# Adding the split products' terms high part first, with a later wait for the low part, and new step orders, in a two-layer cross-attention kernel

## Chip, cores and metric

One NeuronCore of one Trainium2 chip. The metric is the device time of one launch in microseconds (us); lower is better. The kernel before takes 5678.94 us, the median of three runs (5677.91 to 5679.73).

## What is computed

Two transformer blocks, one after the other, over 64 batches of 256 tokens of width 256, with a context of 120 tokens, 16 heads of width 16 and a hidden width of 1024. Cut to what matters:

```python
# block 0                                         # block 1 (ctx is normalised; mask on the scores)
x = x + mha(ln1(x), ln1(x), causal) @ wo          xq, c = ln(x), ln(context)
x = x + mha(ln2(x), ctx) @ wo                     x = x + softmax(mask(q @ k.T * s)) @ v @ proj_w + proj_b
x = x + relu(ln3(x) @ w1 + b1) @ w2 + b2          x = x + gelu(ln(x) @ fc1 + b1) @ fc2 + b2
```

## The kernel before

**Split products.** Each projection and each feed-forward product must be close to float32, but runs in TensorE's shorter format (fp32r). So each operand is kept as two tiles, a rounded high part (`hi`) and the rest (`lo`), and `product` (L891) adds three matmuls per 128 rows of contraction: high by high, low by high, high by low. With two tiles of contraction and two output halves a product is 12 matmuls. The operand that the kernel itself makes is split in two steps. ScalarE writes `hi` from the PSUM bank (L619, L622 with a bias, L603 with ReLU or GELU) and signals `f_ready`; VectorE subtracts `hi` from the bank and writes `lo` (L792, L795), and signals `lo_ready`. For the hidden layer ("up") ScalarE writes `hi` for both halves (L603), then the full value into a buffer (L611), and signals `f_ready` only then; VectorE subtracts (L790). L611 of one up waits until VectorE has read the buffer of the up before it in the same slot. A PSUM bank is free again once its readers are done.

**Waits.** `split_ready` (L907) makes a product wait for `lo_ready`, the last event of the split, ahead of its first matmul, in q, k, o_proj, up 0 and each down. v has no wait of its own, as its tokens are those of k or q.

**Slots, phases, order.** Two batches are in flight, one in each slot, half an iteration apart. A batch's work is a list of steps, cut in `phase1` and `phase2` (L190, L193, L200, L201). In each half turn one slot (A below, the one that is ahead) does its phase 2, and the other (b) its phase 1; then they change places. `merge` (L84) interleaves the two lists by the run lengths in `RUNS` (L77): so many steps of A, so many of b, and so on. All five engines go through this one merged order, each doing its part of every step, strictly in order (`in_both_slots`, L401). The order is written out by hand as numbers; nothing plans it at run time. Block 0 has 64 batches, thus 62 steady half turns, and block 1 the same. Each block also has a start, where both slots are filled one step after the other, and an end.

Steps by name: *max* (scores for the row maximum, reduced by VectorE, L813), *c* (the maxima transposed, L1001, and copied into the queries by ScalarE, L628), *scores* (L1016 and others, then exp on ScalarE, L651), *weighted* (probabilities by values, L1051), *heads* (ScalarE copy, L658), *turned* (transposes, L1061, then VectorE L818 and L820), *o_t* and *normal_t* (transposes ahead of a split, L936), *stats* and *normal* (layer norm, VectorE L760 to L780, GpSimd L574 for the root), *bias* (GpSimd, L582). The three ring banks of PSUM per slot are handed out in the order of the slot's steps (`take_bank`, L871): a step waits until the reader of the step three earlier in its slot is done.

TensorE's order in a half turn before, where it matters here (s, c: self and cross attention; numbers are the step's parts):

```
block 0  b max s1,0  b max s1,1  b max s1,2  A max c0,0 ... A weighted c1  A scores c2  A turned c0
         A scores c3  b scores s3  A weighted c2  A weighted c3  b weighted s2  b weighted s3
         A turned c1  A k s  A q s  b turned s1  A o_t c  b k c  b o_t s  A o_proj c  A v s  b v c
         b o_proj s  A normal_t ln3  A up 0  A up 1  A max s0,0  b normal_t ln2  A down 0
         A max s0,1  A up 2  A max s0,2  A down 1  A max s0,3  A up 3  b q c  A max s0,4  A down 2
         A max s0,5  A down 3  A c s0
block 1  b max 1,0  b max 1,1  b scores 0  b max 1,2  b max 1,3  b scores 1  A normal_t cn  b c 1 ...
         A down 0  A q  b weighted 2  b weighted 3  b turned 1  A v  b o_t  A up 2  b o_proj
         A max 0,0  A down 1  A max 0,1  A up 3 ...  A c 0  b up 0  b up 1
```

Of the kernel before, what the change touches and what calls it, by code (L numbers as in the profile page):

```python
# [7 lines left out]
ACT = mybir.ActivationFunctionType  # L8
# [3 lines left out]
P = 128  # L12
BATCH = 64
SEQ = 256
# [50 lines left out]
def ring_before(n, total, size):  # L65

    if n >= size:
# [66 lines left out]
def layer(nc, which, x_in, ctx_in, mask_in, x_out, weights, vectors):  # L134
# [99 lines left out]
    with stack:  # L234
# [44 lines left out]
        for s in range(SLOTS):  # L279
# [52 lines left out]
            v.f_ready = signal("f_ready", "act", split_events(split_jobs))  # L332
            v.v_ready = signal("v_ready", "act", events("v"))
# [256 lines left out]
        def _(act):  # L590
# [4 lines left out]
            def step(s, seq, what, ending=False):  # L595
                v = slots[s]
                if what[0] == "split" and what[1] == "up":
# [3 lines left out]
                    for m in range(2):  # L601
                        at, column = slice(m * half, (m + 1) * half), 2 * what[2] + m
                        act.activation(hi[:, at], bank[:, at], ACT.Relu if first else ACT.Gelu,  # L603
                                       bias=b1[:, column:column + 1])
# [239 lines left out]
        def _(pe):  # L844
# [61 lines left out]

            def split_ready(v, seq, step, *job):  # L907

                back = turns_ago(("split", *job), step)
                pe.wait_ge(v.lo_ready.sem, v.lo_ready.value(seq, (*job, parts(job) - 1), back))  # L910

            def step(s, seq, what, ending=False):
# [26 lines left out]
                elif what[0] in ("q", "k"):  # L939
                    if what[0] == "q" or a == "sa":  # L940
                        split_ready(v, seq, what, "normal_t", ln_of[a])
                    else:
                        split_ready(v, seq, what, *(("context",) if first else ("normal_t", "cn")))
# [3 lines left out]
                    for t in range(KT):  # L947
                        last = product(bank[:, t * n:(t + 1) * n], columns((w_hi[w], w_lo[w]), t * P, P),
                                       columns(tokens, 0, n))
                    last.then_inc(v.ring_ready.sem, 1)  # L950
                elif what[0] == "v":
# [3 lines left out]
                    for u in range(tiles):  # L955
                        out = bank[0:rows, u * D:(u + 1) * D]
                        last = product(out, columns(tokens, u * P, rows), columns((w_hi[w], w_lo[w]), 0, D),
                                       stop=w not in folded)
                        if w in folded:
                            last = pe.matmul(out, v_rows[:, 0:rows], v_b[:, :], start=False, stop=True)  # L960
                    last.then_inc(v.ring_ready.sem, 1)
# [102 lines left out]
                elif what[0] == "o_proj":  # L1064
                    w = f"{a}_o"
                    split_ready(v, seq, what, "o_t", a)
                    o = [x[:, 0:2 * SEQ].rearrange("p (k n) -> p k n", k=2) for x in (v.big_hi, v.big_lo)]
                    bank = take_bank(v, seq, what)
                    for u in range(QT):
                        last = product(bank[:, u * D:(u + 1) * D], columns(o, u * P, P),  # L1070
                                       columns((w_hi[w], w_lo[w]), 0, D))
                    last.then_inc(v.ring_ready.sem, 1)
                elif what[0] == "up":
                    if a == 0:
                        split_ready(v, seq, what, "normal_t", ffn_ln)
# [58 lines left out]
```

## Time and profile before

| | |
|---|---|
| Median of three runs | 5678.94 us (5677.91 to 5679.73) |
| Profiled execution, its own time | 5677.11 us |
| Its span, first to last instruction | 5675.3 us |
| TensorE busy (matmul) | 5204.2 us, 92% |
| VectorE busy | 3377.1 us, 60% |
| ScalarE busy | 3221.9 us, 57% |
| Instructions | 111880 |

A busy share counts the time in which an engine has at least one instruction under way. Block 0 takes the first 60% of the span, block 1 the rest. The granted clock is TensorE's, as a share of 2.4 GHz. A timeline line gives start, duration, engine, code line, and in brackets how long the engine stood idle before and which engine's work ended that.

### The profile page before, as it was taken

To read this page: it belongs to the slowest core of one execution; us is meant where nothing else is said; L and a number is where in the kernel's file an instruction comes from. 1 tells how busy PE (TensorE), PEld (TensorE's weight loads), DVE (VectorE), ACT (ScalarE), POOL (GpSimd) and SP (SyncE) were. 2 spreads that over 40 slices of the span, in tenths; PEclk is the share of its full clock that TensorE was granted. 3 is DMA by queue.
4 is the path that set the end of the run, shared out by engine and by line. 5 is a ranking of instruction groups with operands and counts; after the bars stand their busy time and mean duration, and the time that the engine had idled before them with its cause. 6 is when DMAs were issued, how large, how long until landed. Compare 5 with 4: busy or idle time off the path is not lost. (4 is left out here: it accounts for less than half of the span.)

```text
span 5675.3 us, 111880 instructions
## 1 busy us (share of the span) xinstructions
PE 5204.2 (92%) x44572; PEld 4649.5 (82%) x44572; DVE 3377.1 (60%) x7521; ACT 3221.9 (57%) x6336; POOL 528.3 (9%) x588
## 2 busy tenths in 40 slices
PE   4999999999999999999999995999999999999998
PEld 4888888888888888888888874888888888888887
DVE  5666666666666666666666654555555555555554
ACT  1555555555555555555555552666566566666565
POOL 0000000000000000000000000111111111111111
PEclk7999999999999999999999996999999999999999
DMA  3444444454444445444444432222222222222221
GB/s 70 63 63 69 69 67 62 69 68 67 62 70 67 68 61 71 66 68 61 72 65 68 61 56 52 53 55 59 53 58 53 58 56 58 53 54 60 53 58 41
DMA packets 449103, 348.45 MB, mean 61 GB/s; under 512 B 164528, under 2 KB 447568, under 8 KB 448592
## 3 DMA queue, kind: packets, MB, share of 16 engines
q1 hardware_dynamic: 448592, 341.30, 36.9%
q8 instruction: 362, 5.93, 0.5%
q14 instruction: 149, 1.22, 0.1%
HBM read 59.00 MB, written 33.55 MB: 16 GB/s over the span
## 5 line engine op out<-in xcount | busy, mean ns | idle before, releaser
L813 DVE TENSOR_REDUCE L_neg<-L_ring 128x4 f32<-128x480 f32 (+2 forms) x1792 | 1124.6, 667 | 141.0 <-PE L_ring L978 98.5
L651 ACT ACTIVATE L_probs<-L_ring 120x512 f32<-120x512 f32 (+1 forms) x1792 | 960.2, 604 | 257.4 <-PE L_ring L1019 126.3
L603 ACT ACTIVATE L_big_hi<-L_ring,L_b 128x256 fp32r<-128x256 f32 x1024 | 432.0, 477 | 682.8 <-PE L_ring L896 666.3
L1016 PE MATMUL L_ring<-L_qs,L_ks 104*120 104x256 f32 (+1 forms) x3072 | 624.7, 303 | 118.8 <-DVE L_neg L813 111.0
L790 DVE TENSOR_TENSOR L_big_lo<-L_split,L_big_hi 128x512 fp32r<-128x512 f32 x512 | 354.0, 691 | 552.6 <-ACT L_split L611 551.7
L896 PE MATMUL L_ring<-L_ht_hi,L_w_hi 128*128 128x256 f32 x2048 | 594.9, 290 | 91.8 <-DVE L_ht_lo L792 91.8
L1016 PEld LDWEIGHTS L_ring<-L_qs,L_ks 104*120 104x120 f32 (+1 forms) x3072 | 465.3, 192 | 207.6 <-DVE L_neg L813 124.3
L628 ACT ACTIVATE L_qs<-L_ring 8x1024 fp32r<-8x1024 f32 x384 | 390.4, 1017 | 389.2 <-PE L_ring L1001 382.5
L896 PE MATMUL L_acc<-L_w_hi,L_big_hi 128*128 128x256 f32 x2048 | 587.3, 287 | 20.9 <-DVE L_big_lo L790 18.2
L896 PE MATMUL L_acc<-L_w_lo,L_big_hi 128*128 128x256 f32 x2048 | 576.6, 282 | 0.0
L896 PE MATMUL L_acc<-L_w_hi,L_big_lo 128*128 128x256 f32 x2048 | 575.2, 281 | 0.0
L896 PE MATMUL L_ring<-L_ht_lo,L_w_hi 128*128 128x256 f32 x2048 | 574.6, 281 | 0.0
L896 PE MATMUL L_ring<-L_ht_hi,L_w_lo 128*128 128x256 f32 x2048 | 574.5, 281 | 0.0
L896 PEld LDWEIGHTS L_ring<-L_ht_hi,L_w_hi 128*128 128x128 f32 x2048 | 388.0, 189 | 114.8 <-DVE L_ht_lo L792 107.6
L1051 PE MATMUL L_acc<-L_probs,L_v 120*32 120x256 f32 (+2 forms) x8192 | 478.1, 363 | 0.4 <-ACT L_probs L651 0.4
L795 DVE SCALAR_TENSOR_TENSOR L_probs<-L_ring,L_qk_b,L_probs 128x256 fp32r<-128x256 f32 (+1 forms) x640 | 261.3, 450 | 325.0 <-ACT L_probs L622 316.4
L611 ACT ACTIVATE L_split<-L_ring,L_b 128x256 f32<-128x256 f32 x1024 | 429.8, 477 | 22.9 <-DVE L_big_lo L790 21.1
L622 ACT ACTIVATE L_probs<-L_ring,L_qk_b 128x256 fp32r<-128x256 f32 (+1 forms) x640 | 255.2, 453 | 323.9 <-PE L_ring L896 323.9
L574 POOL TENSOR_TENSOR L_ln_rstd<-L_ln_rstd,L_minus_half 128x2 f32<-128x2 f32 x192 | 133.5, 695 | 3202.9 <-DVE L_ln_rstd L768 3149.4
L896 PEld LDWEIGHTS L_acc<-L_w_hi,L_big_hi 128*128 128x128 f32 x2048 | 385.9, 188 | 38.7 <-issue 32.7
L978 PE MATMUL L_ring<-L_ks,L_qs 96*128 96x240 f32 x2048 | 402.5, 294 | 15.6 <-DMA L_qs<-L_probs 12.1
L896 PEld LDWEIGHTS L_acc<-L_w_hi,L_big_lo 128*128 128x128 f32 x2048 | 386.3, 189 | 5.2
(197 smaller groups left out, 12537.6 us busy)
## 6 DMA issues: line engine op xcount, KB each, us to landing
L_qs<-L_probs SPq DMA_DIRECT2D x1152, 128.0 KB, 4.2
L_ks<-L_probs SPq DMA_DIRECT2D x384, 128.0 KB, 4.5
L_ks<-L_probs SPq DMA_DIRECT2D x768, 60.0 KB, 3.5
L_xin<-in_x SPq DMA_DIRECT2D x64, 256.0 KB, 4.2
middle<-L_x SPq DMA_DIRECT2D x64, 256.0 KB, 4.0
L_xin<-middle SPq DMA_DIRECT2D x64, 256.0 KB, 3.1
out<-L_x SPq DMA_DIRECT2D x64, 256.0 KB, 2.2
L_cin<-in_ctx SPq DMA_DIRECT2D x128, 120.0 KB, 4.0
```

The costliest lines, as they stand in the source:

```text
L603: act.activation(hi[:, at], bank[:, at], ACT.Relu if first else ACT.Gelu, bias=b1[:, column:column + 1])
L611: last = act.activation(v.full[:, at], bank[:, at], ACT.Relu if first else ACT.Gelu, bias=b1[:, column:column + 1])
L622: act.activation(hi[:, t * n:(t + 1) * n], bank[:, t * n:(t + 1) * n], ACT.Identity, bias=qk_b[:, column:column + 1]).then_inc(v.f_ready.s ...
L628: act.activation(v.qs[rows, :, :].rearrange("p (r t) n -> p t r n", t=KT)[:, what[2], :, :], bank_of(v, what)[rows, 0:SEQ].rearrange("p (a ...
L651: act.activation(probs_of(v, (a, g))[0:rows, 512 * n:512 * n + 512], bank_of(v, (*what, n))[0:rows, :], ACT.Exp, scale=DK ** -0.5).then_in ...
L790: last = dve.tensor_tensor(lo, v.full, hi.bitcast(F32), ALU.subtract)
L795: last = dve.scalar_tensor_tensor(lo[:, at], bank_of(v, job)[:, at], qk_b[:, column:column + 1], hi[:, at].bitcast(F32), ALU.add, ALU.subt ...
L813: dve.tensor_reduce(out, scores, AX.X, ALU.max, negate=True).then_inc(v.maxed.sem, 1)
L896: last = pe.matmul(out, stationary[x][k], moving[y][k], start=start and k == 0 and i == 0, stop=stop and k == tiles - 1 and i == 2)
L978: last = pe.matmul(halves[u], qs[:, pair, u * P:(u + 1) * P], ks[:, pair, :, 0:CTX], start=u == 0, stop=not masked and u == 1)
L1016: last = pe.matmul(two[:, i, :], ks[:, pair, e, 0:keys], qs[:, pair, :], start=i == 0, stop=first and a == "ca" and i == 1)
L1051: last = pe.matmul(out, v.v[0:keys, k, 4 * g + j, :], moving, start=k == 0, stop=k == 1 or a == "ca")
```

## The change

`product` now takes a list of outputs and a list of terms, so that a product is issued in two calls: first the two terms that need only the high part of the operand just made (8 of 12 matmuls, over both output halves), then a wait, then the last term (4 of 12). The number of matmuls and of weight loads written is the same. The start flag is now on the first matmul of a bank alone. Waits: q, k, o_proj and up 0 wait for `f_ready` ahead of the product and for `lo_ready` ahead of the last third. down waits for a new signal, `h_ready`, which ScalarE gives after the second L603 of an up, and for `lo_ready` ahead of the last third. In v, o_proj and down the two leading terms have the same stationary tile, one behind the other. The run lengths of both blocks are new.

```diff
-            def product(out, stationary, moving, start=True, stop=True):
-                tiles = len(stationary[0])
-                for k in range(tiles):
-                    for i, (x, y) in enumerate(((0, 0), (1, 0), (0, 1))):
-                        last = pe.matmul(out, stationary[x][k], moving[y][k], start=start and k == 0 and i == 0,
-                                         stop=stop and k == tiles - 1 and i == 2)
+            def product(outs, terms, start=False, stop=False):
+                sums = [(out, stationary[x][k], moving[y][k]) for out, stationary, moving in outs
+                        for k in range(len(moving[0])) for x, y in terms]
+                for n, (out, stationary, moving) in enumerate(sums):
+                    last = pe.matmul(out, stationary, moving, start=start and n == 0, stop=stop and n == len(sums) - 1)
                 return last
...
+            v.h_ready = signal("h_ready", "act", [(("split", *job), job) for job in up_jobs])
...
+                    last.then_inc(v.h_ready.sem, 1)
...
                 elif what[0] in ("q", "k"):
-                        split_ready(v, seq, what, "normal_t", ln_of[a])
+                    pe.wait_ge(v.f_ready.sem, v.f_ready.value(seq, (*job, 0), back))
...
+                    product(outs, ((0, 0), (1, 0)), start=True)
+                    pe.wait_ge(v.lo_ready.sem, v.lo_ready.value(seq, (*job, 0), back))
+                    product(outs, ((0, 1),), stop=True).then_inc(v.ring_ready.sem, 1)
...
                 elif what[0] == "down":
-                    split_ready(v, seq, what, "up", a)
+                    pe.wait_ge(v.h_ready.sem, v.h_ready.value(seq, ("up", a), back))
...
+                    product(outs, ((0, 0), (0, 1)), start=a == 0)
+                    pe.wait_ge(v.lo_ready.sem, v.lo_ready.value(seq, ("up", a, 0), back))
+                    last = product(outs, ((1, 0),), stop=a == 3)
```

`RUNS`, both blocks:

```diff
-    [0, 3, 4, 1, 1, 3, 3, 1, 1, 1, 1, 1, 2, 1, 2, 2, 3, 1, 8, 1, 2, 1, 1, 1, 1, 1, 3, 1, 2, 1, 1, 3, 2, 1, 2,
-     1, 2, 1, 1, 1, 5, 1, 2, 1, 7, 2, 5],
-    [1, 3, 1, 1, 1, 2, 2, 1, 1, 1, 1, 1, 1, 1, 2, 2, 2, 1, 2, 1, 1, 3, 2, 1, 1, 3, 3, 1, 6, 2, 2, 5],
+    [0, 1, 2, 2, 3, 3, 1, 1, 2, 1, 2, 2, 2, 1, 2, 2, 8, 1, 1, 1, 2, 3, 2, 1, 8, 4, 3, 1, 1, 1, 2, 1, 1, 1, 7,
+     2, 1, 1, 2, 1, 9],
+    [0, 1, 1, 1, 1, 3, 1, 1, 3, 1, 1, 2, 2, 3, 1, 1, 5, 1, 1, 2, 1, 1, 1, 2, 1, 1, 1, 1, 3, 1, 4, 2, 1, 1, 1,
+     4],
```

What they give on TensorE, in the same stretches as above:

```
block 0  b max s1,0  A max c0,0  b max s1,1  b max s1,2 ... A weighted c1  b turned s0  A scores c2
         b scores s3  A turned c0  A scores c3  b weighted s2  b weighted s3  A weighted c2
         A weighted c3  b turned s1  A turned c1  A k s  A q s  A o_t c  b k c  b o_t s  A o_proj c
         A v s  b v c  b o_proj s  A normal_t ln3  A up 0  A up 1  A max s0,0  A down 0  A max s0,1
         b normal_t ln2  A up 2  b q c  A max s0,2  A down 1  A max s0,3  A up 3  A max s0,4
         A down 2  A max s0,5  A down 3  A c s0
block 1  b max 1,0 ... as before ...  b scores 3  A normal_t qn  A down 0  A q  b weighted 2
         b weighted 3  A v  b turned 1  A up 2  b o_t  b o_proj  A max 0,0 ... as before
```

In block 1 the other engines' order changes too: VectorE does *normal cn* after both of *max 1,2* and *max 1,3* (before, between them), and it does the low part of up 2 (L790) ahead of the o_proj addition (L832), no longer behind it.

## Rows read from the trace of the kernel before

**Rows 1.** The page's parts 1 and 2: busy time; clock in 40 slices.

```profile
PE 5204.2 (92%) x44572; PEld 4649.5 (82%) x44572; DVE 3377.1 (60%) x7521; ACT 3221.9 (57%) x6336; POOL 528.3 (9%) x588
PEclk7999999999999999999999996999999999999999
```

**Rows 2.** Windows: half turns, stages; us, PE, PEld, DVE, ACT, POOL busy, clock, DMA, GB/s.

```profile
1894.37:1946.02 51.65, 49.09 (x437) 43.26 (x435) 32.68 (x69) 29.91 (x60) 3.34 (x4) 1.00 0.48 66
4554.60:4587.56 32.96, 30.23 (x263) 27.76 (x262) 18.84 (x45) 20.36 (x41) 4.90 (x5) 1.00 0.27 57
4621.41:4655.36 33.95, 31.45 (x264) 28.95 (x263) 18.87 (x45) 20.45 (x41) 4.90 (x5) 0.95 0.26 55
...
3500.00:5600.00 2100.00, 1927.58 (x16103) 1770.02 (x16103) 1164.73 (x2774) 1259.78 (x2404) 300.45 (x307) 0.96 0.26 55
142.00:3300.00 3158.00, 3001.40 (x26527) 2643.98 (x26530) 1996.75 (x4215) 1829.72 (x3667) 203.54 (x244) 1.00 0.46 67
```

**Rows 3.** Timeline, block 0, normal_t ln3 to down 0.

```profile
1876.38 0.60 ACT L619 ACTIVATE L_ht_hi<-L_ring 128x512 fp32r<-128x512 f32 x1 [1.49 <-PE L_ring L936]
1877.01 0.69 DVE L792 TENSOR_TENSOR L_ht_lo<-L_ring,L_ht_hi 128x512 fp32r<-128x512 f32 x1 [0.30 <-ACT L_ht_hi L619]
1877.75 0.38 PE L896 MATMUL L_ring<-L_ht_hi,L_w_hi 128*128 128x256 f32 x1 [1.41 <-DVE L_ht_lo L792]
1877.98 0.28 PE L896 MATMUL L_ring<-L_ht_hi,L_w_lo 128*128 128x256 f32 x1
...
1879.77 1.69 DVE L780 TENSOR_SCALAR L_z<-L_x,L_ln_mv,L_ln_rstd 128x256 f32<-128x256 f32 x2 [0.80 <-POOL L_ln_rstd L574]
1880.66 0.39 PE L985 MATMUL L_ring<-L_ks,L_qs 96*128 96x512 f32 x1
1881.38 0.68 DVE L790 TENSOR_TENSOR L_big_lo<-L_split,L_big_hi 128x512 fp32r<-128x512 f32 x1
1882.20 0.36 PE L896 MATMUL L_acc<-L_w_hi,L_big_hi 128*128 128x256 f32 x1 [0.25 <-DVE L_big_lo L790]
1884.07 0.28 PE L896 MATMUL L_ring<-L_ht_hi,L_w_hi 128*128 128x256 f32 x1
1884.88 0.68 DVE L792 TENSOR_TENSOR L_ht_lo<-L_ring,L_ht_hi 128x512 fp32r<-128x512 f32 x1
```

**Rows 4.** Timeline, block 0, cross-attention scores to o_proj.

```profile
1910.07 0.52 PEld L1016 LDWEIGHTS L_ring<-L_qs,L_ks 104*120 104x120 f32 x4 [0.59 <-ACT L_qs L628]
1911.31 0.28 PEld L1016 LDWEIGHTS L_ring<-L_qs,L_ks 104*120 104x120 f32 x2 [0.19 <-ACT L_probs L651]
1916.07 0.60 ACT L658 ACTIVATE L_heads<-L_acc 128x512 f32<-128x512 f32 x1 [0.70 <-PE L_acc L1051]
1922.04 0.19 PEld L896 LDWEIGHTS L_ring<-L_ca_o_hi,L_big_hi 128*128 128x128 f32 x1 [0.24 <-DVE L_big_lo L792]
```

**Rows 5.** Timeline, block 1, turned 1 to o_proj; then the start of a half turn.

```profile
4571.41 0.66 PE L1061 MATMUL L_ring<-L_ident,L_heads 128*128 128x128 f32 x4 [0.72 <-ACT L_heads L658]
4572.88 0.42 PEld L936 LDWEIGHTS L_ring<-L_ident,L_z 128*128 128x128 f32 x4 [0.19 <-DVE L_z L820]
4573.57 0.60 ACT L619 ACTIVATE L_big_hi<-L_ring 128x512 fp32r<-128x512 f32 x1 [0.26 <-PE L_ring L936]
4574.95 0.19 PEld L896 LDWEIGHTS L_ring<-L_ca_o_hi,L_big_hi 128*128 128x128 f32 x1 [0.21 <-DVE L_big_lo L792]
...
4589.54 0.69 DVE L790 TENSOR_TENSOR L_big_lo<-L_split,L_big_hi 128x512 fp32r<-128x512 f32 x1 [0.90 <-ACT L_split L611]
4590.15 1.22 DVE L813 TENSOR_REDUCE L_neg<-L_ring 128x4 f32<-128x480 f32 x2
4590.85 0.50 PE L1016 MATMUL L_ring<-L_qs,L_ks 104*120 104x256 f32 x2 [1.75 <-DVE L_neg L813]
```

**Rows 6.** Timeline, block 0: the last matmul of k and the first of q.

```profile
1503.97 0.28 PE L896 MATMUL L_ring<-L_ht_lo,L_sa_k_hi 128*128 128x256 f32 x1
1504.09 0.28 PE L896 MATMUL L_ring<-L_ht_hi,L_sa_q_hi 128*128 128x256 f32 x1
```

**Rows 7.** Groups by line: one stationary tile written for two matmuls in a row.

```profile
L981 PE MATMUL L_ring<-L_mask,L_ident_r 128*128 128x240 f32 x1024 | 209.9, 288 | 0.0
L981 PEld LDWEIGHTS L_ring<-L_mask,L_ident_r 128*128 128x128 f32 x1024 | 164.6, 201 | 0.0
```

More of the change, by code:

```diff
@@ L939, in step @@
                 elif what[0] in ("q", "k"):
-                    if what[0] == "q" or a == "sa":
-                        split_ready(v, seq, what, "normal_t", ln_of[a])
-                    else:
-                        split_ready(v, seq, what, *(("context",) if first else ("normal_t", "cn")))
+                    job = ("normal_t", ln_of[a]) if what[0] == "q" or a == "sa" else \
+                        ("context",) if first else ("normal_t", "cn")
+                    back = turns_ago(("split", *job), what)
+                    pe.wait_ge(v.f_ready.sem, v.f_ready.value(seq, (*job, 0), back))
                     n, tokens = (SEQ, nt) if what[0] == "q" or a == "sa" else (CTX, ct)
@@ L946, in step @@
                     bank = take_bank(v, seq, what)
[L947 to L950, printed above, removed]
+                    outs = [(bank[:, t * n:(t + 1) * n], columns((w_hi[w], w_lo[w]), t * P, P), columns(tokens, 0, n))
+                            for t in range(KT)]
+                    product(outs, ((0, 0), (1, 0)), start=True)
+                    pe.wait_ge(v.lo_ready.sem, v.lo_ready.value(seq, (*job, 0), back))
+                    product(outs, ((0, 1),), stop=True).then_inc(v.ring_ready.sem, 1)
                 elif what[0] == "v":
@@ L954, in step @@
                     bank = take_bank(v, seq, what)
[L955 to L961, printed above, removed]
+                    outs = [(bank[0:rows, u * D:(u + 1) * D], columns(tokens, u * P, rows),
+                             columns((w_hi[w], w_lo[w]), 0, D)) for u in range(tiles)]
+                    product(outs, ((0, 0), (0, 1)), start=True)
+                    for out, _, _ in outs if w in folded else ():
+                        pe.matmul(out, v_rows[:, 0:rows], v_b[:, :], start=False, stop=False)
+                    product(outs, ((1, 0),), stop=True).then_inc(v.ring_ready.sem, 1)
                 elif what[0] == "max":
@@ L1084, in step @@
                         take_sum(v, seq, ("down", 3))
-                    split_ready(v, seq, what, "up", a)
+                    back = turns_ago(("split", "up", a), what)
+                    pe.wait_ge(v.h_ready.sem, v.h_ready.value(seq, ("up", a), back))
                     hidden = [x[:, 2 * SEQ * (a % 2):2 * SEQ * (a % 2 + 1)].rearrange("p (k n) -> p k n", k=2)
                               for x in (v.big_hi, v.big_lo)]
-                    for u in range(QT):
-                        last = product(v.acc[:, u * D:(u + 1) * D], columns(hidden, u * P, P),
-                                       [[x[:, 2 * a + k, :] for k in range(2)] for x in (w2_hi, w2_lo)],
-                                       start=a == 0 and u == 0, stop=a == 3 and u == 1)
+                    outs = [(v.acc[:, u * D:(u + 1) * D], columns(hidden, u * P, P),
+                             [[x[:, 2 * a + k, :] for k in range(2)] for x in (w2_hi, w2_lo)]) for u in range(QT)]
+                    product(outs, ((0, 0), (0, 1)), start=a == 0)
+                    pe.wait_ge(v.lo_ready.sem, v.lo_ready.value(seq, ("up", a, 0), back))
+                    last = product(outs, ((1, 0),), stop=a == 3)
                     if a == 3:
```

33 lines of the change are left out of this document (18 added, 15 removed).

## The prediction

> **What bounds the kernel now.** I read the page first [rows 1]: TensorE is busy 92% of the span, the next engine 60%, and its clock is full from the first slices of block 0 to its end and nearly so in block 1. So TensorE's own work is the bound, and what can be won is its idle time and its clock. The busy windows then give the unit of the sum [rows 2]: a half turn takes 51.65 us in block 0 and 32.96 or 33.95 us in block 1. 62 of each make 3202 and about 2075 us, 5277 of the 5675.3 us of the span. Then the timelines, for where TensorE stands still: in block 0 ahead of up 0 and down 0 [rows 3], in the attention and ahead of o_proj [rows 4]; in block 1 around turned 1 and o_proj, and 1.75 us at the start of each half turn [rows 5].
>
> The change can't make a matmul cheaper: the number of matmuls is the same, and two neighbours stand 0.12 us apart [rows 6]. It moves waits and steps. I follow one half turn of each block through the new order, with durations from the rows.
>
> **Block 0, tail.** Today up 0 starts at 1877.75, behind the low part of ln3 (1877.01 for 0.69) [rows 3]. The high part ends at 1876.98, so up 0 can start at 1877.04, 0.71 us earlier. Its first 8 matmuls take some 1.04 us, and the low part is there at 1877.70, ahead of the last third at 1878.08: the second wait costs nothing.
> down 0 now stands right behind max s0,0. Up 0 and up 1 take 2.91 us (1877.75 to 1880.66), so down 0 could start near 1880.30 and reach its last third at 1881.25. But the low part of up 0 ends at 1882.06, and that doesn't move: on VectorE it is behind the normal ln2 (1.69 us for two, beside GpSimd's bias addition), whose chain starts from work that the product order leaves alone. So **a new stall of some 0.85 us** stands inside down 0. It ends near 1882.6; a max (0.36) and normal_t ln2 (0.36) follow, and up 2 starts at 1883.3 where it now starts at 1884.07 [rows 3]. Net gain 0.77 us. Behind up 2 comes q c, moved forward by some 4 us. Its high part is ready in time. Its last third would be at 1885.65, and the low part of ln2 ends at 1885.56: a slack of 0.1 us. Its six transfers are issued earlier too, ahead of the first cross-attention max that needs them, which the new order places 1.4 us earlier. After that the content is as before, and the last c waits for VectorE by about nothing.
>
> **Block 0, o_proj.** TensorE's load waits 0.24 us for the low part of o_t [rows 4]. The new wait is for the high part, ready some 0.7 us earlier: 0.24 us gained.
>
> **Block 0, attention.** Small stalls stand there, 0.59 us behind ScalarE's copy of c and 0.19 us behind an exp, with a few like them [rows 4], of which some 0.2 us each is the usual changeover after weighted. The new order puts turned s0, scores s3 and the weighted pair of s into them, worth about 0.5 us. But turned c1 now comes 0.4 us after weighted c3, and ScalarE's copy of the heads takes 0.60 us [rows 4] and two hand-overs: 0.3 us of new stall. Net 0.2 us, between 0 and 0.6. The head of the half turn, where VectorE reduces without a pause, gives 0.05 us (0 to 0.4).
>
> Sum 0.77 + 0.24 + 0.2 + 0.05 = 1.26 us a half turn, times 62: **78 us**.
>
> **Block 1.** Three stalls go: 0.72 us ahead of turned 1 (v now fills it), 0.19 us ahead of o_t (up 2 fills it) and 0.21 us ahead of o_proj [rows 5], 1.12 us. One comes: o_proj stands directly behind o_t, and ScalarE's high copy takes 0.60 us [rows 5]; with its hand-overs 0.7 us. The normalised context is ready about 0.1 us later, as VectorE does both maxima first. Net 0.32 us, times 62: **20 us**. The o_proj addition on VectorE now waits for the low part of up 2, which waits for a table load and four activations. By the rows that eats nearly all the slack that normal_t n2 has now, and no more. The largest stall stays: at the start of a half turn TensorE waits 1.75 us for a reduction that is queued behind the low part of up 1 (4589.54), which waits for ScalarE [rows 5]; neither the steps nor their order change there.
>
> **Starts and ends.** The 400 us outside the steady half turns hold a few such products: 5 us.
>
> **The added waits.** 11 per half turn in block 0 and 8 in block 1 now stand inside a product. Where a wait is already met, the first matmul of q follows the last of k after 0.12 us [rows 6], as inside a product. Where one was not, the second matmul comes 0.23 us after the first [rows 3], 0.11 us more. I take 0, as the nearest row is a met wait, and keep 0.11 us for the range.
>
> **Repeated stationary tile.** In v, o_proj and down two neighbours now have the same stationary tile. Where the kernel already does that, 1024 matmuls have 1024 loads [rows 7]: nothing is dropped, so I add nothing. The Trainium skill ("TensorE: Matmul & The Clock Gate", section "Step-by-step: what each phase is for") says that loading is kept apart from computing so that one load can serve many matmuls; by that the pairs would run a little faster. The trace doesn't agree, as each written matmul carries its own load.
>
> **Sum.** 78 + 20 + 5 = 103 us off the profiled execution's 5677.1 us gives 5574 us; the median of the runs stands 1.8 us above that execution, so 5576 us.
>
> **Rivals.**
> *More comes.* The stalls that I leave (0.85 us inside down 0, 0.3 at turned c1, 0.7 ahead of o_proj in block 1) rest on my following three engines, and an order of this kind may hide them. With 1.0 us more per half turn in block 0 and 0.4 in block 1, that is 87 us more, 5489 us. For it: block 0 still has over 2.5 us per half turn outside busy matmuls [rows 2]. Against: the low part of up 0 is tied to VectorE's queue. If the clock in block 1 stays full as well, it is up to 45 us more. Chance 0.20.
> *Less comes.* The slacks of 0.1 us (q c, normal_t n2) fail, and VectorE's queue takes back the tail beyond up 0. Then about 0.7 us per half turn of block 0 is left and nothing in block 1: 5634 us. It covers the case that most low parts were in time anyway. Chance 0.10.
> *Slower: a wait inside a product breaks the flow even when it is met.* At 0.11 us each, 19 x 62 x 0.11 = 130 us are lost against 103 gained: 5706 us. It decides from 0.087 us per wait. Against it: the 0.12 us between k and q [rows 6]. Chance 0.05.
> *The clock.* In block 1 some half turns run at 0.95 and take 0.99 us longer, and the stage has 0.96, so about three in four do; block 0, with stalls up to 1.41 us, has 1.00 [rows 2, 3]. If new stalls brought a dip into every half turn of both blocks, some 79 more times 0.99 us would be 78 us: 5654 us. The Trainium skill (same page, section "A second HAM failure mode: psum-queue depth-cycling") says that short, frequent idling between groups of matmuls is enough to make the clock oscillate. In block 0 the trace doesn't show that, in block 1 it does. The stalls of block 0 become shorter, so chance 0.03.
> *Loads are shared.* 52 pairs per two half turns, at most 0.01 us each (the 0.12 us spacing against the smallest between such matmuls, 0.11 us [rows 3]), 62 times: 32 us, 5544 us. Chance 0.02.
>
> **Numbers.** Forecast 5576 us with 0.60; its own range 5535 to 5625 from the bounds above (attention and head 0 to 1.0 us, block 1 0 to 0.8 us). Taking in most of both neighbours gives 5480 to 5655 us. 0.2%, about what a measurement can tell from no change, is 11 us. Faster 0.92, same 0.03, slower 0.05.
>
> **What would show it.** In the changed profile: up 0's first load follows ScalarE's high part by 0.06 us; a wait of some 0.85 us on L790's result in the middle of down 0; none between the thirds of q, k, up 0; no wait of turned 1 on the heads in block 1, and one of 0.7 us of o_proj on ScalarE; the 1.75 us at the start of its half turns unchanged; half turns of about 50.4 and 32.6 us; 44572 matmuls and as many loads. Wrong would be: spacings over 0.2 us behind met waits, half turns of block 0 above 51 us, or a clock under 1.00 there.

## The result and the profile after

The changed kernel takes 5584.95 us, the median of four runs (5582.57 to 5587.22), beside 5678.42 us for the kernel before in the same comparison: a ratio of 0.9834, with a 95% interval of 0.9822 to 0.9845. The forecast was 5576 us. The profiled execution spans 5580.8 us.

Line numbers move by about three: 896 is now 899 (matmuls of a product), 790 and 792 are 793 and 795 (low parts), 813 is 816 (row maximum), 1016 is 1013 (scores). In the kernels of the experiments they move by a few more.

The page's parts 1 and 2:

```profile
PE 5162.5 (93%) x44572; PEld 4651.9 (83%) x44572; DVE 3340.0 (60%) x7521; ACT 3208.2 (57%) x6336; POOL 528.5 (9%) x588
PEclk7999999999999999999999997999999999999999
```

The matmuls and the weight loads are as many as before [rows 1]. Putting two matmuls with the same stationary tile side by side dropped no load, and PEld's busy time stayed (4649.5 before). The windows of neighbouring half turns and of the two stages (us; PE, PEld, DVE, ACT, POOL busy; clock; DMA share; GB/s):

```profile
1800.18:1850.89 50.71, 48.40 (x437) 43.11 (x435) 32.35 (x69) 29.91 (x60) 3.31 (x4) 1.00 0.44 68
1850.89:1901.29 50.40, 48.70 (x438) 43.19 (x435) 32.39 (x69) 29.91 (x60) 3.33 (x4) 1.00 0.48 68
4598.42:4632.19 33.77, 31.33 (x264) 28.69 (x263) 18.49 (x45) 20.20 (x40) 4.91 (x5) 0.95 0.26 54
4632.19:4665.02 32.83, 30.23 (x263) 27.82 (x262) 18.58 (x45) 20.19 (x40) 4.91 (x5) 1.00 0.28 58
3480.00:5500.00 2020.00, 1871.38 (x15719) 1736.59 (x15718) 1120.36 (x2715) 1213.11 (x2346) 296.92 (x302) 0.96 0.26 56
```

Against [rows 2], a half turn of block 0 went from 51.65 to 50.4 or 50.7 us. In block 1 it is 32.8 us at full clock and 33.8 at 0.95, both hardly less than before. I cut every trace at the first matmul of each half turn:

| | before | after | forecast of the difference |
|---|---|---|---|
| block 0, 62 steady half turns, total | 3211.5 us | 3134.7 us, -76.8 | -78 |
| median half turn | 51.63 us | 50.39 us | |
| block 1, 62 steady half turns, total | 2084.6 us | 2079.5 us, -5.1 | -20 |
| median half turn | 33.89 us | 33.73 us | |
| half turns of block 1 with a dip of the clock | 44 of 62 | 50 of 62 | |
| mean half turn of block 1 without a dip | 32.92 us | 32.68 us | |
| mean half turn of block 1 with one | 33.91 us | 33.75 us | |
| starts and ends | 379.2 us | 366.6 us, -12.6 | -5 |

A half turn has a dip where part of it ran at a granted clock of 0.5, which is 1.2 GHz. So the sum came out by one term that was nearly right (block 0) and an error of 15 us in block 1, half of which the starts and ends gave back, which is luck. The places that the argument was about, in the timeline of block 0, from ln3's split to q c:

```profile
1883.85 0.60 ACT L622 ACTIVATE L_ht_hi<-L_ring 128x512 fp32r<-128x512 f32 x1 [1.49 <-PE L_ring L933]
1884.48 0.69 DVE L795 TENSOR_TENSOR L_ht_lo<-L_ring,L_ht_hi 128x512 fp32r<-128x512 f32 x1 [0.30 <-ACT L_ht_hi L622]
1884.50 0.39 PE L899 MATMUL L_ring<-L_ht_hi,L_w_hi 128*128 128x256 f32 x1 [0.69 <-ACT L_ht_hi L622]
...
1885.42 0.28 PE L899 MATMUL L_ring<-L_ht_hi,L_w_lo 128*128 128x256 f32 x1
1885.54 0.63 PE L899 MATMUL L_ring<-L_ht_lo,L_w_hi 128*128 128x256 f32 x4
...
1887.24 1.69 DVE L783 TENSOR_SCALAR L_z<-L_x,L_ln_mv,L_ln_rstd 128x256 f32<-128x256 f32 x2 [0.80 <-POOL L_ln_rstd L576]
...
1888.11 0.28 PE L899 MATMUL L_acc<-L_w_hi,L_big_hi 128*128 128x256 f32 x1
...
1888.85 0.68 DVE L793 TENSOR_TENSOR L_big_lo<-L_split,L_big_hi 128x512 fp32r<-128x512 f32 x1
...
1889.58 0.74 PE L899 MATMUL L_acc<-L_w_hi,L_big_lo 128*128 128x256 f32 x4 [0.36 <-DVE L_big_lo L793]
```

Read it from the third line. Up 0 starts 0.05 us after ScalarE's high part ends (1884.45), while VectorE has just begun the low part; the idle time in the bracket is 0.69 us where it was 1.41 [rows 3]. Its last third starts at 1885.54, 0.12 us after the matmul ahead of it and after a wait that had been met since 1885.17: a met wait leaves no gap. Down 0 has its new stall in the middle, 0.36 us, for L793, which stands on VectorE right behind the two L783 of normal ln2.

TensorE's longest waits over the whole run (total us, times, longest):

```profile
PE L_ring L1013 <- DVE L_neg L816: 110.8, 63, 1.8
PE L_ring L899 <- ACT L_ht_hi L622: 45.4, 66, 0.7
PE L_ring L899 <- ACT L_big_hi L622: 44.6, 65, 0.7
PE L_ring L982 <- DMA L_qs<-L_probs: 31.7, 23, 11.2
...
PE L_acc L899 <- DVE L_big_lo L793: 16.1, 39, 0.7
```

Among those of the kernel before were:

```profile
PE L_ring L896 <- DVE L_ht_lo L792: 95.2, 67, 1.9
PE L_ring L1061 <- ACT L_heads L658: 47.4, 66, 0.7
```

The wait for L792's low part became 45.4 us for the high part. That of turned 1 for the heads went, and 44.6 us of o_proj on ScalarE came in its place (second and third line of the first list). The first line, 1.75 us at the start of a half turn of block 1, is as large as before. The fourth was not foreseen: max s0,0 of block 0 waits for q s's transfers (15.6 us of it in 20 places inside block 0's steady part, at most 1.1 us each; the 11.2 us stand outside it). The last one is the stall inside down.

### The profile page after: what moved, and what is told of

Its sections match the earlier page's. It is cut to its first block and busy times, and to the rows that moved or that the text cites. A ratio compares the mean times of both kernels' runs of the same rounds, so it can differ in the third digit from the quotient of the medians.

```text
span 5580.8 us, 111884 instructions
## 1 busy us (share of the span) xinstructions
PE 5162.5 (93%) x44572; PEld 4651.9 (83%) x44572; DVE 3340.0 (60%) x7521; ACT 3208.2 (57%) x6336; POOL 528.5 (9%) x588
## 5 line engine op out<-in xcount | busy, mean ns | idle before, releaser
L816 DVE TENSOR_REDUCE L_neg<-L_ring 128x4 f32<-128x480 f32 (+2 forms) x1792 | 1110.0, 666 | 150.9 <-PE L_ring L975 93.4
L793 DVE TENSOR_TENSOR L_big_lo<-L_split,L_big_hi 128x512 fp32r<-128x512 f32 x512 | 353.2, 690 | 656.3 <-ACT L_split L614 655.4
L1013 PE MATMUL L_ring<-L_qs,L_ks 104*120 104x256 f32 (+1 forms) x3072 | 611.0, 302 | 112.4 <-DVE L_neg L816 110.8
L899 PE MATMUL L_ring<-L_ht_hi,L_w_hi 128*128 128x256 f32 x2048 | 530.0, 292 | 44.7 <-ACT L_ht_hi L622 44.7
L899 PE MATMUL L_acc<-L_w_hi,L_big_hi 128*128 128x256 f32 x2048 | 521.4, 286 | 3.2 <-ACTq L62 2.1
L899 PE MATMUL L_acc<-L_w_lo,L_big_hi 128*128 128x256 f32 x2048 | 510.6, 282 | 0.0
L899 PE MATMUL L_ring<-L_ht_hi,L_w_lo 128*128 128x256 f32 x2048 | 506.2, 280 | 0.0
L899 PEld LDWEIGHTS L_acc<-L_w_lo,L_big_hi 128*128 128x128 f32 x2048 | 385.9, 188 | 5.0
L899 PEld LDWEIGHTS L_ring<-L_ht_hi,L_w_lo 128*128 128x128 f32 x2048 | 387.9, 189 | 0.0
L1048 PEld LDWEIGHTS L_acc<-L_probs,L_v 120*32 120x32 f32 (+1 forms) x8192 | 223.1, 110 | 160.4 <-issue 46.2
```

The costliest lines, as they stand in the source:

```text
L793: last = dve.tensor_tensor(lo, v.full, hi.bitcast(F32), ALU.subtract)
L816: dve.tensor_reduce(out, scores, AX.X, ALU.max, negate=True).then_inc(v.maxed.sem, 1)
L899: last = pe.matmul(out, stationary, moving, start=start and n == 0, stop=stop and n == len(sums) - 1)
L1013: last = pe.matmul(two[:, i, :], ks[:, pair, e, 0:keys], qs[:, pair, :], start=i == 0, stop=first and a == "ca" and i == 1)
L1048: last = pe.matmul(out, v.v[0:keys, k, 4 * g + j, :], moving, start=k == 0, stop=k == 1 or a == "ca")
```

## The experiments

All ran beside the kernel before, on its chip. Times are medians with their range; a ratio is to the kernel before, with its 95% interval. The first three take the change apart.

**e1_products_only**: the changed products, the old order.

```diff
-    [0, 1, 2, 2, 3, 3, 1, 1, 2, 1, 2, 2, 2, 1, 2, 2, 8, 1, 1, 1, 2, 3, 2, 1, 8, 4, 3, 1, 1, 1, 2, 1, 1, 1, 7,
...
-    [0, 1, 1, 1, 1, 3, 1, 1, 3, 1, 1, 2, 2, 3, 1, 1, 5, 1, 1, 2, 1, 1, 1, 2, 1, 1, 1, 1, 3, 1, 4, 2, 1, 1, 1,
...
+    [0, 3, 4, 1, 1, 3, 3, 1, 1, 1, 1, 1, 2, 1, 2, 2, 3, 1, 8, 1, 2, 1, 1, 1, 1, 1, 3, 1, 2, 1, 1, 3, 2, 1, 2,
...
+    [1, 3, 1, 1, 1, 2, 2, 1, 1, 1, 1, 1, 1, 1, 2, 2, 2, 1, 2, 1, 1, 3, 2, 1, 1, 3, 3, 1, 6, 2, 2, 5],
```

> The changed kernel's code with the old run lengths of both blocks: the waits alone. My theory, by following the old order: in block 0 up 0 starts 0.7 us earlier, but normal_t ln2 behind it waits for VectorE, so only some 0.5 us of that stay, and 0.24 us at o_proj: half turns of 50.9 us against 51.6. Block 1: 0.25 us at o_proj, some 33.4 us on average. In all about 5607 us. Rival (the orders carry the gain, the waits are hidden anyway): 5650 us or more.

Measured 5607.74 us (5606.45 to 5608.68), 0.9879 (0.9863 to 0.9896), as expected. Block 0 took 3162.0 us, 49.5 us less than before, and the new order takes off another 27.3 us there. Block 1 took 2069.7 us, 14.9 us less than before and 9.8 us less than in the changed kernel. In block 1 the new order costs time; the products are what saves.

**e2_orders_only**: the old products with one wait each, the new order.

```diff
-    [0, 3, 4, 1, 1, 3, 3, 1, 1, 1, 1, 1, 2, 1, 2, 2, 3, 1, 8, 1, 2, 1, 1, 1, 1, 1, 3, 1, 2, 1, 1, 3, 2, 1, 2,
...
-    [1, 3, 1, 1, 1, 2, 2, 1, 1, 1, 1, 1, 1, 1, 2, 2, 2, 1, 2, 1, 1, 3, 2, 1, 1, 3, 3, 1, 6, 2, 2, 5],
+    [0, 1, 2, 2, 3, 3, 1, 1, 2, 1, 2, 2, 2, 1, 2, 2, 8, 1, 1, 1, 2, 3, 2, 1, 8, 4, 3, 1, 1, 1, 2, 1, 1, 1, 7,
...
+    [0, 1, 1, 1, 1, 3, 1, 1, 3, 1, 1, 2, 2, 3, 1, 1, 5, 1, 1, 2, 1, 1, 1, 2, 1, 1, 1, 1, 3, 1, 4, 2, 1, 1, 1,
...
```

> The kernel before with the new run lengths alone; every product still waits for the low part ahead of its first matmul. My theory: the new orders put products close behind what they need and pay only with the split wait. Block 0: down 0 waits in full for the low part of up 0, q c for that of ln2, half turns of some 51.8 us; block 1: o_proj waits some 1.6 us right behind o_t, 34.1 us on average. About 5720 us, slower than before. Rival (the orders carry at least half of the gain): 5630 us or less.

Measured 5833.9 us (5833.43 to 5836.51), 1.0278 (1.0263 to 1.0293): slower as expected, but by 114 us more than I had worked out: the median half turn of block 0 was 52.50 us where 51.8 was expected, and the mean of block 1 35.3 us where 34.1 was. Its waits:

```profile
PE L_ring L1017 <- DVE L_neg L814: 110.8, 63, 1.8
PE L_ring L897 <- DVE L_big_lo L793: 107.8, 128, 1.4
PE L_acc L897 <- DVE L_big_lo L791: 100.1, 128, 1.4
PE L_ring L897 <- DVE L_ht_lo L793: 95.0, 67, 1.9
```

The second line is o_proj behind o_t, the third down behind its up. With one wait each costs up to 1.4 us, 208 us together. In the changed kernel the same places cost 44.6 us for o_proj, and 16.1 us in 39 places within a down. The orders put a product close behind the work that makes its operand; only a product that can start on the high part bears that. Alone -1.2% and +2.8%, together -1.7%: what the orders are worth depends on the products, so the two parts of the change can't be judged apart.

**e3_met_waits**: the kernel before, each wait repeated in the middle of each half of the product, where it is always met: 2432 waits more (38 in a pair of half turns, 64 times).

```diff
                     for i, (x, y) in enumerate(((0, 0), (1, 0), (0, 1))):
+                        if met and k == 1 and i == 0:
+                            pe.wait_ge(*met)
```

> The kernel before with the wait of each q, k, o_proj, up 0 and down written once more in the middle of each of its two halves, where it is always met: 22 more waits per half turn of block 0, 16 per half turn of block 1, 2356 in the steady part. My theory: a met wait inside a product costs nothing, 5678 us within 6 us. Rival (each met wait breaks the flow for 0.11 us): some 260 us more, 5937 us; at a quarter of that price 5743 us.

Measured 5677.78 us (5674.82 to 5681.57, ten runs), 1.0002 (0.9992 to 1.0011). The interval's upper end is 6.2 us, so 2432 met waits cost at most 0.003 us each. The rival of 0.11 us each would have been 268 us. It falls.

**e4_block1_filled**: the changed kernel; in block 1 the stall of o_proj behind o_t is filled with up 2, and turned 1 has down 0 ahead of it.

```diff
-    [0, 1, 1, 1, 1, 3, 1, 1, 3, 1, 1, 2, 2, 3, 1, 1, 5, 1, 1, 2, 1, 1, 1, 2, 1, 1, 1, 1, 3, 1, 4, 2, 1, 1, 1,
-     4],
+    [0, 1, 1, 1, 1, 3, 1, 1, 3, 1, 1, 2, 2, 3, 3, 1, 1, 1, 1, 2, 1, 1, 2, 2, 1, 2, 5, 1, 4, 2, 1, 1, 1, 4],
...
-        phase2 = ... + next_qkv[:2] + next_x[2:] + down[0] + \
-            next_qkv[2:4] + [("bias", "qn")] + next_qkv[4:] + ...
+        phase2 = ... + next_qkv[:2] + next_x[2:] + \
+            next_qkv[2:4] + down[0] + [("bias", "qn")] + next_qkv[4:] + ...
```

TensorE's order there is then q, ..., weighted 3, down 0, turned 1, v, o_t, up 2, o_proj.

> The changed kernel with another order in block 1: q and scores 3 ahead, down 0 between weighted 3 and turned 1, v behind turned 1, up 2 between o_t and o_proj, and the o_proj addition ahead of up 2's low part on VectorE again. My theory: the stall ahead of o_proj in block 1 (0.84 us in the changed kernel) is what its order cost, and each of the three hand-overs there can be filled: half turns shorter by 0.9 us, about 5530 us. Rival (the time comes back at the start of the half turn, where TensorE waits for a reduction, or in the clock): 5570 us or more.

Measured 5544.29 us (5542.58 to 5545.45), 0.9767 (0.9752 to 0.9781). Block 1 fell from 2079.5 to 2036.1 us and block 0 stayed (3133.9 us). That is 0.70 us per half turn. By the half turns without a dip it is 0.50 us (32.68 to 32.18), or 31 us: the stall of 0.84 us behind o_t was time that other steps can fill. The other 12 us are the clock, as 37 half turns dip and no longer 50. It is 14 us less good than expected; some 10 us of that is max 0,0, which now sometimes waits for q's transfers and starts 0.29 us behind the matmul ahead of it in the mean, where 0.12 is usual.

**e5_normal_behind_up0**: the changed kernel; in block 0 b's normal ln2 stands behind A's split of up 0 on VectorE.

```diff
-    [0, 1, 2, 2, 3, 3, 1, 1, 2, 1, 2, 2, 2, 1, 2, 2, 8, 1, 1, 1, 2, 3, 2, 1, 8, 4, 3, 1, 1, 1, 2, 1, 1, 1, 7,
+    [0, 1, 2, 2, 3, 3, 1, 1, 2, 1, 2, 2, 2, 1, 2, 2, 8, 1, 1, 1, 2, 3, 2, 1, 8, 4, 3, 1, 1, 1, 2, 1, 3, 1, 5,
```

> The changed kernel with one step moved in block 0: the normalisation ln2 comes behind the split of up 0 instead of ahead of up 0, which matters to VectorE alone. My theory: the stall inside down 0 is VectorE's queue order and goes; the wait of max s0,0 for transfers of q, 1.1 us in every other half turn, stays and now counts, so that about half of the 0.93 us that the two cost together is won: 0.4 us per half turn on average, about 5560 us. Rival 1 (the stall is the low part itself, late by ScalarE's pace): 5585 us. Rival 2 (the transfers are no bound): 0.9 us per half turn, 5530 us.

Measured 5561.49 us (5560.35 to 5562.94), 0.9796 (0.9781 to 0.981). Block 0 fell from 3134.7 to 3113.7 us, its median half turn from 50.39 to 49.87. The waits of block 0 in it:

```profile
PE L_ring L899 <- ACT L_ht_hi L622: 41.9, 61, 0.7
PE L_ring L982 <- DMA L_qs<-L_probs: 17.6, 22, 1.1
```

No wait of down 0 for L793 is among the larger ones any more, so the 1.69 us of L783 ahead of it in the queue did delay the low part, as the prediction had it. But it isn't the whole cause, as e12 below shows. The wait for transfers is left.

**e6_k_loads_later** and **e7_both_block0**: whose transfers does max s0,0 wait behind? These move the issue of the cross-attention keys' six transfers on SP from the split of k c to normal_t ln2, in the changed kernel and in e5.

```diff
-                elif what[0] == "split" and what[1] == "k":
+                elif what == ("normal_t", "ln2") or what[0] == "split" and what[1] == "k" and not (first and what[2] == "ca"):
+                    if what[0] == "normal_t":
+                        what = ("split", "k", "ca")
```

> The changed kernel, where in block 0 the six transfers of the cross-attention keys are issued at normal_t ln2 instead of right behind the split of k c, so that they no longer share the queue with those of q s. My theory: the wait of max s0,0 for transfers goes, but down 0 stands behind it and waits for VectorE until the same moment: no gain, 5585 us within 6 us. Rival (the transfers set the half turn): 0.5 us per half turn, 5555 us or less.

> The two edits before together. My theory: both reasons for the same 0.93 us are gone, block 0 at about 49.5 us per half turn, 5530 us, more than the sum of the two alone. Rival (another wait close behind takes it back): 5560 us or more.

Measured 5583.03 us (5577.26 to 5584.45), 0.9831 (0.9817 to 0.9846), and 5562.36 us (5557.49 to 5567.83), 0.9797 (0.9783 to 0.9812): the times of the changed kernel and of e5. In e6 the wait for transfers is still there, 17.8 us in 22 places, as in e5. For e7 I had expected 5530 us; that was wrong. SP's queue in the changed kernel, and the window around the wait, show why:

```profile
1824.74 3.89 SPq L545 DMA_DIRECT2D L_ks<-L_probs  x6
1828.67 3.86 SPq L533 DMA_DIRECT2D L_qs<-L_probs  x6
1832.58 4.80 SPq L545 DMA_DIRECT2D L_ks<-L_probs  x6
```

```profile
1830.00:1833.00 3.00, 3.00 (x27) 2.85 (x25) 1.76 (x8) 1.04 (x3) 0.70 (x1) 1.00 1.16 115
```

```profile
1837.90 0.50 PE L982 MATMUL L_ring<-L_ks,L_qs 96*128 96x512 f32 x1 [1.05 <-DMA L_qs<-L_probs]
```

q s's transfers are the middle group. The cross-attention keys are the third and stand behind them, where they delay nobody; the self-attention keys are the first and stand ahead. The sixteen DMA engines have no idle time there (the column after the clock, DMA share, is 1.16).

**e12_half_keys**: e5, with the self-attention keys' transfers carrying half of each row. This kernel leaves out half of the keys' data.

```diff
+                            if first and what[2] == "sa":
+                                src = part[P // 2 * e:P // 2 * (e + 1), 0:KT * n]\
+                                    .rearrange("p (k n) -> p k n", k=KT)[:, :, 0:n // 2]
+                                sp.dma_start(v.ks[row:row + DK, :, e, 0:n // 2].bitcast(F32), src.bitcast(F32))\
+                                    .then_inc(v.k_loaded.sem, 16)
+                                continue
```

> The kernel with the normalisation ln2 behind up 0 (5561 us), in which the six transfers of the self-attention keys carry only the first half of each row; it leaves out the other half of the keys, so its scores are of other data. Theory 1 (the transfers of k and q stand in one queue that the DMA engines work off at their full rate, and the third of q's lands too late for max s0,0): the queue ahead of it is a third shorter, the wait goes, half turns of block 0 fall from 49.87 and above to some 49.5 us, about 5535 us. Theory 2 (the issue rate, 0.64 us each, or the split itself sets it): 5561 us as before.

Measured 5541.44 us (5539.87 to 5545.65), 0.9757 (0.9742 to 0.9771). The stage of block 0 fell by another 16 us, to 3097.9 us, and no wait for transfers is left; a smaller one within down 0 stands in its place:

```profile
PE L_ring L905 <- ACT L_ht_hi L628: 41.9, 61, 0.7
...
PE L_acc L905 <- DVE L_big_lo L799: 10.5, 61, 0.3
```

So the cause of the wait for transfers is the data of the keys that are queued ahead: the six issues of the keys still take 3.85 us, and only their data was halved.

The smaller wait shows what the stall inside down 0 is made of. In e12, with max s0,0 no longer late and L783 no longer ahead, the last third of down 0 still starts 0.34 us late in the mean. One such place (L590 is GpSimd's bias addition, L799 the low part of up 0):

```profile
1163.03 1.30 POOL L590 TENSOR_TENSOR L_x<-L_x,L_b 128x512 f32<-128x512 f32 x1
...
1163.69 1.19 DVE L799 TENSOR_TENSOR L_big_lo<-L_split,L_big_hi 128x512 fp32r<-128x512 f32 x1 [1.39 <-ACT L_split L620]
...
1164.93 0.38 PE L905 MATMUL L_acc<-L_w_hi,L_big_lo 128*128 128x256 f32 x1 [0.17 <-DVE L_big_lo L799]
```

The low part takes 1.19 us here (median 1.18 in the 61 places beside the bias addition) and 0.69 us in the 183 others. In the changed kernel it takes 0.69 us everywhere, and the two L783 pay instead: 1.7 us for the pair in the 61 places beside the bias addition, 0.7 us in the 61 others. So e5 didn't only take the 1.69 us out of the way. It also put the low part beside GpSimd's addition, and in e5 that stays hidden because max s0,0 is late. The 0.5 us that the low part loses there are more than the 0.34 us of the stall, but no run moved the bias addition itself, so this stays an argument.

**e10_k_ahead**: e5, with k s ahead of both turned steps in block 0, so that its transfers leave earlier.

```diff
-        phase2 = [("prefetch",)] + ca[:at] + next_norm + ca[at:] + next_qkv[:4] + output("ca") + next_qkv[4:] + ...
+        phase2 = [("prefetch",)] + ca[:at] + next_norm + ca[at:-1] + next_qkv[:2] + ca[-1:] + next_qkv[2:4] + \
+            output("ca") + next_qkv[4:] + ...
```

> The kernel with the normalisation ln2 behind up 0 (5561 us), and with k s moved ahead of both turned steps in block 0, so that it fills the wait for the heads' copy and its transfers start some 0.8 us earlier. My theory: 0.3 us of the stall ahead of turned c1 and most of the wait of max s0,0 for transfers go, 0.6 us per half turn, about 5525 us. Rival (the time is given back at the next wait, o_proj or up 0): 5550 us or more.

Measured 5565.02 us (5561.13 to 5566.16), 0.9796 (0.9781 to 0.981): nothing gained on e5, where I had expected 36 us. The wait for transfers is gone, and so is the stall ahead of turned c1, but:

```profile
PE L_ring L934 <- DVE L_z L824: 22.5, 61, 0.4
...
PE L_acc L900 <- DVE L_big_lo L794: 11.8, 61, 0.3
```

o_t now waits for VectorE, which does the low part of k s first, and down 0 waits again for a low part that takes 1.2 us beside the bias addition. One wait was turned into two. (The run lengths were adapted here and in e8, to keep the other steps in place.)

**e8_up1_split_later**: e4; in block 1 up 1's split is moved into phase 2, behind max 1,1, on every engine. It tests what the 1.75 us at the start of a half turn are made of.

```diff
-        phase1 = ... + up[0] + up[1]
-        phase2 = [("prefetch",)] + next_context + ...
+        phase1 = ... + up[0] + up[1][:1]
+        phase2 = [("prefetch",)] + up[1][1:] + next_context + ...
```

> The filled block 1 (5544 us) with the split of up 1 moved behind the two maxima of the next half turn, for all engines. My theory: the 1.75 us at the start of a half turn of block 1 are VectorE's queue order (the reduction stands behind the low part of up 1); they fall to about 0.6 us, of which some comes back as a wait for ScalarE's exp behind its table load: 0.5 to 0.8 us per half turn, about 5505 us. Rival (ScalarE's table load and exp set the pace there whatever VectorE does): 5540 us or more.

Measured 5467.74 us (5465.8 to 5472.43), 0.9629 (0.9613 to 0.9645), 76.6 us less than e4 and 37 us better than expected. Block 1 fell from 2036.1 to 1966.4 us. The start of a half turn in its timeline:

```profile
4535.55 0.69 DVE L792 TENSOR_TENSOR L_big_lo<-L_split,L_big_hi 128x512 fp32r<-128x512 f32 x1 [2.46 <-ACT L_split L613]
...
4536.15 1.22 DVE L815 TENSOR_REDUCE L_neg<-L_ring 128x4 f32<-128x480 f32 x2
...
4536.86 0.51 PE L1012 MATMUL L_ring<-L_qs,L_ks 104*120 104x256 f32 x2 [0.17 <-DVE L_neg L815]
4537.13 1.28 ACT L653 ACT_TABLE_LOAD   x1
...
4537.29 0.68 DVE L792 TENSOR_TENSOR L_big_lo<-L_split,L_big_hi 128x512 fp32r<-128x512 f32 x1
...
4539.07 0.49 PE L974 MATMUL L_ring<-L_ks,L_qs 96*128 96x240 f32 x2 [0.93 <-ACT L_probs L653]
```

VectorE does its first two reductions ahead of up 1's low part (the L792 at 4537.29, no longer before the reductions), and TensorE's wait of 1.75 us is 0.17. A new one of 0.93 us comes behind ScalarE's table load and exp. By the half turns without a dip the gain is 0.54 us per half turn (32.18 to 31.64), 33 us in all. The rest is the clock, in the windows of e4 and of e8:

```profile
3480.00:5300.00 1820.00, 1713.68 (x14458) 1582.28 (x14456) 1044.96 (x2492) 1115.90 (x2159) 271.49 (x277) 0.97 0.27 57
```

```profile
3480.00:5300.00 1820.00, 1749.06 (x14989) 1603.33 (x14990) 1081.51 (x2585) 1146.82 (x2240) 281.50 (x287) 1.00 0.28 59
```

The granted clock goes from 0.97 to 1.00. In e4 37 of 62 half turns have a dip, and they are 1.1 us longer than the others (33.29 against 32.18 us), 41 us in all; in e8 a single one has, and is 4.7 us longer. So 36 us came from the clock, and with the 33 us these are the 70 us by which block 1 fell. (The medians differ by 6 us more than the two profiled executions, which took 5542.58 and 5472.43 us.) The clock gave back as much as the shorter stall itself; the expectation had left it out, which accounts for its miss of 37 us.

**e11_best** is e10's block 0 with e8's block 1. **e13_best2** is e11 with the split of k s behind turned c1, to give o_t VectorE back.

```diff
-        phase2 = ... + ca[at:-1] + next_qkv[:2] + ca[-1:] + next_qkv[2:4] + ...
+        phase2 = ... + ca[at:-1] + next_qkv[:1] + ca[-1:] + next_qkv[1:4] + ...
```

> The edits of block 0 of the run with k s ahead together with those of block 1 of the run with up 1's split moved (5468 us). The two blocks run one after the other, so the gains add up: 5468 less what the block 0 edits bring against 5585, about 5410 us. Rival (a lower clock or the shared end takes some back): 5440 us or more.

> The fastest version so far (5452 us), with the split of k s behind turned c1 in block 0, so that VectorE writes z of turned c1 ahead of the low part of k s. My theory: the new stall ahead of o_t in the kernel with k s ahead (0.53 us) is VectorE's queue order and goes, and the keys' transfers start only some 0.3 us later: half turns of block 0 of 49.65 us against 50.15, about 5422 us. Rival (the transfers of q are late again at max s0,0, or the wait inside down 0 grows): 5445 us or more.

Measured 5452.09 us (5450.52 to 5458.21), 0.96 (0.9584 to 0.9616), and 5451.25 us (5450.73 to 5454.04), 0.9598 (0.9582 to 0.9614). They beat both kernels, but each missed its first expectation, by 42 and 29 us. That the gains of the two blocks add up held (block 0's edits bring 19.9 us on the changed kernel and 15.7 us on e8); e11's expectation had counted on e10's forecast, which failed. In e13 o_t's wait didn't go; its releaser changed:

```profile
PE L_ring L933 <- DVE L_probs L798: 28.3, 61, 0.5
```

o_t writes into the PSUM bank that k s used, and with k s's split later that bank comes free later. The order within VectorE's queue and the ring of banks pull against each other there. An order that satisfies both was not tried. In both runs no half turn of block 1 has a dip.

## Why the prediction was right

The total was right, and most of the mechanism with it, but by parts that partly offset each other.

**Up 0 in block 0.** It starts 0.05 us behind the high part (forecast 0.06), and the wait lost 0.72 us (forecast 0.71). No gap stands between its thirds.

**Down 0.** The forecast was a stall of 0.85 us. I found 0.35 us inside down 0 in the mean (its last third starts 0.47 us behind the matmul ahead of it, where 0.12 is usual), and ahead of max s0,0 0.51 us (0.63 against 0.12), which is the wait for q s's transfers, as all of it is gone in e12: 0.86 us together. So the term has the right size with only half of the right cause. As max s0,0 starts late, down 0 starts late too, and VectorE is nearly done by then. The step that I left out is the transfers: I checked that q c's land in time for the maxima that the order pulls forward, and didn't check q s's, although up 0 and max s0,0 come 0.7 us earlier. e12 shows the queued keys to be the cause; e5 and e12 show the part that is VectorE's, and that it is made longer by GpSimd's bias addition, first at L783 and then at the low part.

**o_proj and attention of block 0.** The wait of o_proj c is gone (it starts 0.03 us behind the transpose ahead of it, where it was 0.28), turned c1 stalls for 0.29 us (forecast 0.3), and q c's last third has no stall. The half turn came to 50.39 us against 50.4, but two errors cancel in that. From ln3's high part to up 2 the gain is 0.61 us (7.10 to 6.49 in the mean) and not 0.77. Behind up 2 0.10 us are lost, as the last c now waits for VectorE a little. From the start of the half turn to ln3's high part, thus in the head, the attention and o_proj, 0.70 us are won (34.27 to 33.56), where 0.49 were forecast.

**Block 1.** This term failed in size: 0.32 us per half turn was forecast, and the totals give 5.1 / 62 = 0.08 us. By steps: o_proj's stall is 0.84 us and not 0.70, as the timeline shows:

```profile
4618.36 0.60 PE L933 MATMUL L_ring<-L_ident,L_z 128*128 128x128 f32 x4
4619.00 0.60 ACT L622 ACTIVATE L_big_hi<-L_ring 128x512 fp32r<-128x512 f32 x1 [1.90 <-PE L_ring L933]
...
4619.65 0.38 PE L899 MATMUL L_ring<-L_ca_o_hi,L_big_hi 128*128 128x256 f32 x1 [0.69 <-ACT L_big_hi L622]
```

From the last transpose's start (4618.70, as four stand 0.11 us apart) to o_proj's start are 0.95 us, less the spacing 0.84. In the half turns without a dip the mean fell by 0.23 us (32.92 to 32.68), 14.5 us in all, so at full clock the term was short by 0.09 us only.

The rest is the clock, which the sum held constant. 50 half turns dip and not 44, about 1.05 us each, 53 us and not 44: 9.4 us of the gain were lost to it. Chance is unlikely: of the traces, the six with the changed kernel's block 1 (the changed kernel, e5, e6, e7, e10 and e12) have 49 to 52 such half turns, the two with the old one (before and e3) 44 and 45. The new products with the old order have 48 (e1). Which stall brings the dips isn't shown by this. That the whole order of block 1 costs time beside the old one is shown by e1 (9.8 us: 6 us at full clock, 3.5 us by two more dips), and that its stall behind o_t could be filled by e4 (43 us).

**Outside the half turns** the gain was 12.6 us instead of 5. I didn't look into these stretches, so that this excess made up for half of block 1's shortfall is luck.

**The rivals.** That met waits cost something is refuted by e3. Shared loads would have given fewer loads than matmuls: there are 44572 of both. The clock in block 0 stayed at 1.00; the rival of more dips came true only in block 1 and there for 9.4 us. The stalls left in the sum were there (0.29 us at turned c1, 0.84 ahead of o_proj, 0.86 around down 0), so "more comes" fell with them, though e4 and e5 show that another order wins part of it. The slacks of 0.1 us of q c and normal_t n2 held, and with them "less comes" fell. The change was no loss, but e2 shows that the orders alone are one: without the late wait they cost 2.8%.

## What to carry to other kernels

Where an operand is made in two parts, issue all the work that needs only the first part before you wait for the second, and then choose the order of the steps anew: an order that is bad for one form of the wait (+2.8% here, for both blocks) can be good for the other (in block 0 it took off 27 us, in block 1 it cost 10). A stall that a change removes is replaced by the next resource in line (here the DMA queue, then VectorE's queue, then a PSUM bank), so list for each step that moves earlier everything that has to be there by then, the transfers ahead of it in the queue among them. Look for what stands ahead of the missing work on its own engine: e8, the largest gain here (77 us), and e5 (23 us) moved a step in the queue of the engine that was late, and took no work away. Look too at what another engine does at that moment: the same instruction on VectorE took 1.2 us beside one of GpSimd and 0.7 us alone. And count the half turns with a dip of the clock apart from the others, or a gain is put down to the wrong cause.

## What the hardware showed that I had not expected

- Cutting the longest stall of block 1 ended the dips of the granted clock. With 1.75 us at the start of each half turn 44 of 62 half turns have a dip (before), 50 (changed kernel), 48 (e1) and 37 (e4, without the stall of 0.84 us); with the 1.75 us cut to 0.17 and a new stall of 0.93 us, 1 (e8), and in e11 and e13 none. But the dips don't simply follow the sum of the stalls: e2, with the 1.75 us and more stalls than any other run, has 37. Block 0, with steady stalls up to about 1.1 us in the changed kernel and 1.41 us before, has 1.00. A half turn with a dip took about 1 us more, so shortening a stall paid back more than its own length. Other differences between e4 and e8 were not separated from it.
- Transfers from SBUF to SBUF wait behind one another for long. Six of 128 KB each (q s's) landed 7.4 us after their issue (median, 1822 to 1838 us of the changed kernel) with up to 10 issued and not yet landed, and after 4.2 us over the whole run.
- VectorE is slower beside GpSimd's addition of the bias (128x512, 1.28 us). Its two L783 took 1.69 us beside it (L584 at 1887.16), and 0.73 us for the two at 1882.51 without it; a low part of an up takes 1.18 us beside it and 0.69 us without (e5, e10, e12, 61 places each). Not all of VectorE's work is slower there: in block 1 of the changed kernel the reductions L816, which read PSUM, take 0.65 us in the median both beside a bias addition (118 of them) and without one (357).
- After a real wait the second matmul follows the first only after 0.22 us (4619.65 to 4619.87) and not 0.12. Behind transposes it comes after some 0.2 us too, but there the first starts 0.03 us after the last transpose (down in block 1 of the changed kernel), so that nothing is lost. A met semaphore wait between two matmuls costs at most 0.003 us (e3).
